# Linear attention on one core: the keys' bias moves to TensorE, one masked block to ScalarE and GpSimd, and three pieces of work change their slot

## The chip, the cores and the metric

One core of a Trainium2 chip runs the whole program. The metric is the device time of one execution in microseconds. The engines named here are TensorE (PE; PEld is its weight load), VectorE (DVE), ScalarE (ACT), GpSimd (POOL) and SyncE (SP), which here only issues transfers.

## What is computed

32 sequences of 128 tokens with 128 features pass through four gated stages: a causal softmax attention, a mixture of 20 experts, a causal linear attention, and a three-layer network with weights of plus and minus one. The change lies in the third stage, `x = x + tanh(g) * linear_attention(layernorm(x), ctx)`. With 16 heads of 8 features:

```python
Q = queries @ Wq + bq;  K = keys @ Wk + bk;  V = values @ Wv + bv
phi = lambda z: elu(z) + 1              # = max(z, 0) + exp(min(z, 0))
# per head, scanned over the tokens t:
S += outer(phi(K[t]), V[t]);  Z += phi(K[t])
out[t] = (phi(Q[t]) @ S) / (phi(Q[t]) * Z + 1e-6)
y = out @ Wo + bo
```

## The kernel before

The stage works on 8 groups of 4 sequences (a tile is 128 x 512). It is not run as a scan: for each place in a head, TensorE forms a block of scores of all keys by all queries, the part above the diagonal is set to zero, and the block weighs the keys' features. A group has 16 such blocks, two in each of 8 slots. In slot `p` the even block `c = 2p` is multiplied by the triangle `triT` by VectorE (`weigh`, L1201), straight out of its PSUM bank, and the odd block `c = 2p + 1` is copied by ScalarE (L645) and then cleared above the diagonal in place by GpSimd (`mask_causal`, L712 for the last column and L714 for the rest). TensorE writes the blocks of slot `p` to the banks of `RING` (L1330) and two slots later multiplies them on (`weigh_keys`, L1717).

Beside the 8 slots of group `g`, the same loop prepares group `n = g + 1`. `attention_schedule` (L214) runs the bodies (n=0), (n=1, g=0), then six in a loop, then (g=7) alone. Each engine has its own written order of work in a slot, and an engine never passes an instruction that waits. The pieces before the change, by slot:

- TensorE: slot 0 transposes the normalised input (L1695, L1311) once `normed` is there; slot 1 projects queries into bank `M1` (L1674) and values into `M0` (L1676); slot 2 the keys into `M1` (L1681, L1321), when queries have left it; slot 4 the output projection of group g-1 into `M1` (`linear_out`, L1756), when `ksum` has been formed; slot 6 the running sums of the keys' features (`key_sums`, L1688).
- VectorE: slot 0 and 1 half a reciprocal each of the denominators (L1183); slot 1 the minimum for queries (L1209); slot 2 the low part of values (L1213) and the normalised output of group g-1 (L1190); slot 3 `keys_biased`, which adds the bias to the keys (L1220, into `ksum`), and `keys_min` (L1227); slot 4 `queries_low` (L1232: `phiQ` and `QS`, both in SBUF, to `QS`); slot 5 the statistics of the next layer norm (`ln_stats`, L889 to L896); slot 6 `add_y4` (L1172) and the denominators (L1178, L1180).
- ScalarE, each behind the slot's copy: slot 0 copies the transposed input (L546); slot 1 `queries_max` (L628) and the high part of values (L633); slot 2 `queries_exp` (L637); slot 3 the high part of queries (`q_hi`, L598); slot 4 the maximum and exponential of the keys (L605, L607); slot 6 places the keys' features (L619); slot 7 applies the layer norm (L369).
- GpSimd, behind the slot's mask: slot 2 adds up `phiQ` (L846); slot 3 adds the output bias to `X` (`xb_add`, L748, a sum of two SBUF tiles); slot 4 `phiK` (L854); slot 5 the power and the shift of the layer norm (`power`, L722 and L724).
- SyncE: stacks the keys' features and values `KS` into `Kst` (4 transfers, after L1213), then `QS` into `Qst` (4 transfers, after L1232). The first scores of the next group wait for them.

`prepare_rest` (L930) makes the constants of the later stages on VectorE, once, at the end of the first stage.

Of the kernel before, what the change touches and what calls it, by code (L numbers as in the profile page):

```python
# [51 lines left out]
NE4 = 8  # L52
BUFS = 3
# [37 lines left out]
def build(nc, a, out):  # L91
    ctx = ExitStack()
    with ctx:
# [60 lines left out]
        ksum = sb("ksum", [T, GB, D])  # L154
# [5 lines left out]
        bo0 = sb("bo0", [T, D]); bo1 = sb("bo1", [T, D]); bk1 = sb("bk1", [T, D])  # L160
        wg1 = sb("wg1", [D, HID]); bg1 = sb("bg1", [2 * HID, 1]); wg2 = sb("wg2", [2 * HID + 1, 2, E])
# [22 lines left out]
        for name in ("x_first x_second x_rest w_keys w_queries w_values w_rest w_wo gates_in "  # L184
# [64 lines left out]
        def gates_of(n, width=1):  # L249

            at = 1 + (n - 1) % 4 if n else 0
            return G4[:, at:at + width, :, :] if width > 1 else G4[:, at, :, :]

# [96 lines left out]
        def _(act):  # L350
# [244 lines left out]
            def linear_group(n, g, u, t):  # L595
# [5 lines left out]
                def k_exp():  # L601
                    act.wait_ge(S["k3_min"], n + 1)
                    if not known(n, 1):
                        act.wait_ge(S["k3_phi"], n)
                    nc.scalar.activation(zmax["k"], ksum[:, :, :].rearrange("t b d -> t (b d)"), ACT.Relu)\  # L605
                      .then_inc(S["k3_max"], 1)
# [28 lines left out]

                def queries_exp():
                    nc.scalar.activation(zexp["q"], zmin["q"], ACT.Exp).then_inc(S["q3_exp"], 1)  # L637

                for p in range(8):
                    if g is not None:  # L640
                        c = 2 * p + 1
                        act.wait_ge(S["p4b_odd"], g * 8 + (p + 1))
                        if not (known(g, 1) and c < NE4):
                            act.wait_ge(S["p4_pv"], g * 16 + (c + 1 - NE4))
                        nc.scalar.copy(E4[c % NE4].rearrange("s i t -> s (i t)"), RING[c % 4][:, :])\  # L645
                          .then_inc(S["p4_cp"], 1)
# [6 lines left out]
                    if p == 1:  # L653
                        queries_max()
                        values_high()
                    if p == 2:
                        queries_exp()
                    if p == 3:
                        q_hi()
                    if p == 4:  # L660
                        k_exp()
# [34 lines left out]
        def _(pool):  # L696
# [142 lines left out]
            def linear_group(n, g, u, t):  # L839
# [17 lines left out]
                for p in range(8):  # L857
                    if g is not None:
                        pool.wait_ge(S["p4_cp"], g * 8 + (p + 1))
                        mask_causal(E4[(2 * p + 1) % NE4]).then_inc(S["p4_aP"], 1)  # L860
                    if p == 2 and n is not None:
                        phi_q()
                    if p == 3 and not known(g, 1) and g is not None:
# [16 lines left out]
        def _(dve):  # L880
# [49 lines left out]
            def prepare_rest():  # L930
# [3 lines left out]
                v.tensor_scalar_mul(bo1[:, :], bo1[:, :], tg[:, 1:2]).then_inc(S["prep_rest"], 1)  # L934

# [256 lines left out]
            def linear_group(n, g, u, t):  # L1192
# [23 lines left out]
                def keys_biased():  # L1216
                    dve.wait_ge(S["k3_ps"], n + 1)
                    if not known(n, 1):
                        dve.wait_ge(S["k3_max"], n)
# [619 lines left out]
```

## Time and profile before

| | us |
|---|---|
| median of 3 runs | 597.21 (597.02 to 601.64) |
| the profiled execution's own time | 599.37 |
| its span, first to last instruction | 597.6 |
| mean granted TensorE clock | 0.956 of full speed |
| busy: PE, DVE, ACT, POOL | 494.3, 471.1, 398.0, 349.1 |

The linear attention takes about 351 to 499 us of the span. A row of the timeline is: start in us from the span's start, duration in us, engine, line, operation, output<-inputs, shapes, count, and in brackets how long the engine sat idle before it and what released it. Two rows of one engine can overlap a little, as an instruction starts while the one before drains; so the cost of an instruction in a full queue is the distance to the next start, which is called its stride here.

### The profile page before, as it was taken

To read this page: it belongs to the slowest core of one execution; us is meant where nothing else is said; L and a number is where in the kernel's file an instruction comes from. 1 tells how busy PE (TensorE), PEld (TensorE's weight loads), DVE (VectorE), ACT (ScalarE), POOL (GpSimd) and SP (SyncE) were. 2 spreads that over 40 slices of the span, in tenths; PEclk is the share of its full clock that TensorE was granted. 3 is DMA by queue.
4 is the path that set the end of the run, shared out by engine and by line. 5 is a ranking of instruction groups with operands and counts; after the bars stand their busy time and mean duration, and the time that the engine had idled before them with its cause. 6 is when DMAs were issued, how large, how long until landed. Compare 5 with 4: busy or idle time off the path is not lost. (4 is left out here: it accounts for less than half of the span.)

```text
span 597.6 us, 16529 instructions
## 1 busy us (share of the span) xinstructions
PE 494.3 (83%) x5874; PEld 283.3 (47%) x5874; DVE 471.1 (79%) x1283; ACT 398.0 (67%) x949; POOL 349.1 (58%) x508
## 2 busy tenths in 40 slices
PE   3676888888876798989989957787777877999996
PEld 1354555555653443434434324454555554555553
DVE  4576878987767769798897975899999988677663
ACT  3324877878888477988968775776676643565561
POOL 6753566665665738887888884667777663001100
PEclk9997999999996899999999996999999967999999
DMA  7366223331101000000000013333333200001001
GB/s 211 77 130 181 54 53 84 91 92 46 35 2 39 1 2 0 2 0 2 1 2 1 1 21 80 79 89 89 88 88 88 70 2 1 19 18 35 18 18 36
DMA packets 30301, 29.07 MB, mean 49 GB/s; under 512 B 4312, under 2 KB 26768, under 8 KB 30240
## 3 DMA queue, kind: packets, MB, share of 16 engines
q1 hardware_dynamic: 28272, 25.84, 17.3%
q0 software_dynamic: 1104, 2.23, 1.6%
q8 instruction: 37, 0.61, 0.4%
q10 hardware_dynamic: 864, 0.20, 0.2%
q14 instruction: 24, 0.20, 0.1%
HBM read 9.11 MB, written 2.10 MB: 19 GB/s over the span
## 5 line engine op out<-in xcount | busy, mean ns | idle before, releaser
L797 POOL TENSOR_SCALAR_AFFINE_SELECT Eq<-Eq 128x512 f32<-128x512 f32 x128 | 80.9, 657 | 61.7 <-ACT Eq L490 61.7
L490 ACT ACTIVATE Eq<-PB 128x512 f32<-128x512 f32 x128 | 69.6, 600 | 23.8 <-PE PB L1430 23.7
L722 POOL TENSOR_TENSOR rstd<-veps,halfneg 128x4 f32<-128x4 f32 x33 | 33.5, 1016 | 78.0 <-DVE veps L896 76.0
L983 DVE TENSOR_REDUCE rowmax<-PA 128x4 f32<-128x512 f32 x86 | 57.0, 685 | 25.1 <-PE PA L1421 15.9
L559 ACT ACTIVATE Eq<-PO,G 128x128 f32<-128x128 f32 x256 | 69.4, 400 | 7.2 <-PE PO L1598 7.2
L828 POOL TENSOR_TENSOR Eq<-Eq 128x512 f32<-128x512 f32 x48 | 59.8, 1269 | 7.9 <-ACT Eq L559 7.4
L369 ACT ACTIVATE xn<-X,shift,rstd 128x128 f32<-128x128 f32 (+1 forms) x132 | 54.3, 489 | 11.4 <-POOL shift L724 11.1
L1463 PE MATMUL PO<-Eq,Vpad 128*32 128x128 f32 x1024 | 46.6, 295 | 13.4 <-ACT Oraw L475 10.5
L1133 DVE SCALAR_TENSOR_TENSOR X<-PA,G,X 128x128 f32<-128x128 f32 x160 | 43.2, 340 | 6.3 <-PE PA L1598 6.1
L1133 DVE SCALAR_TENSOR_TENSOR X<-PB,G,X 128x128 f32<-128x128 f32 x160 | 43.0, 339 | 0.9 <-PE PB L1598 0.4
L1463 PEld LDWEIGHTS PO<-Eq,Vpad 128*32 128x32 f32 x1024 | 24.6, 113 | 26.0 <-POOL Eq L797 6.2
L1413 PE MATMUL PA<-later_keys,later_rows 32*128 32x128 bf16 x344 | 27.8, 234 | 10.2 <-DVE rowmax L983 10.2
L983 DVE TENSOR_REDUCE rowmax<-PO 128x4 f32<-128x512 f32 x42 | 28.7, 684 | 9.0 <-PE PA L1421 8.9
L712 POOL TENSOR_TENSOR Eq<-Eq,triT 128x4 f32<-128x4 f32 x48 | 12.5, 260 | 39.9 <-ACT Eq L645 39.8
L676 ACT ACTIVATE Kst<-PB 128x512 f16<-128x512 f32 x32 | 18.3, 596 | 25.7 <-PE PB L1776 24.2
L1717 PE MATMUL PO<-Eq,Vpad 128*32 128x128 f32 x768 | 33.7, 288 | 1.6 <-POOL Eq L714 1.4
L1421 PE MATMUL PA<-Kst,Qst 32*128 32x128 f16 x344 | 28.1, 235 | 6.0 <-DMA Qst<-mT 2.6
L714 POOL TENSOR_SCALAR_AFFINE_SELECT Eq<-Eq 128x508 f32<-128x508 f32 x48 | 31.3, 651 | 0.0
L676 ACT ACTIVATE Kst<-PA 128x512 f16<-128x512 f32 x32 | 18.6, 599 | 18.3 <-PE PA L1776 17.8
L889 DVE BATCH_NORM_STATS2 stats<-X 128x6 f32<-128x128 f32 (+1 forms) x132 | 28.4, 276 | 1.6 <-POOL shift L724 1.6
L1413 PEld LDWEIGHTS PA<-later_keys,later_rows 32*128 32x128 bf16 x344 | 16.0, 99 | 27.0 <-issue 26.0
L1430 PE MATMUL PB<-Qst,Kst 32*128 32x128 f16 x512 | 26.9, 224 | 2.2 <-ACT Eq L490 2.2
(325 smaller groups left out, 1499.1 us busy)
## 6 DMA issues: line engine op xcount, KB each, us to landing
Kst<-KS SPq DMA_DIRECT2D x64, 128.0 KB, 2.7
Qst<-QS SPq DMA_DIRECT2D x64, 128.0 KB, 2.7
ctxg<-in_ctxT SPq DMA_DIRECT2D x17, 256.0 KB, 3.0
out_x<-X SPq DMA_DIRECT2D x8, 256.0 KB, 2.3
We<-in_We POOLq DMA_DIRECT2D x1, 1280.0 KB, 10.0
X<-in_x SPq DMA_DIRECT2D x2, 256.0 KB, 4.2
Qst<-mT SPq DMA_DIRECT2D x32, 8.0 KB
k<-in_k POOLq DMA_DIRECT2D x1, 256.0 KB, 4.9
```

What stands on the lines that cost most here:

```text
L369: last = nc.scalar.activation(xn[:, b, :], src[:, b, :], ACT.Identity, bias=shift[:, b:b + 1], scale=rstd[:, b:b + 1])
L490: nc.scalar.activation(Eq[c % NE][:, :, :].rearrange("s q t -> s (q t)"), PB[c % 2][:, :], ACT.Exp)\
L559: last = nc.scalar.activation(SB[k][i][:, j * D:(j + 1) * D], SBANKS[i][:, j * D:(j + 1) * D], ACT.Identity, scale=gates_of(g)[:, 2 + i, E ...
L676: nc.scalar.activation(dst[:, f, :], RING[f][:, :], ACT.Relu).then_inc(S[done], 1)
L722: g_.tensor_tensor(rstd[:, :], veps[:, :], halfneg[:, :], ALU.pow).then_inc(S["ln_pow"], 1)
L797: g_.affine_select(out=Eq[c % NE][:, :, :], in_=Eq[c % NE][:, :, :], compare_op=ALU.is_ge, fill=0.0, base=0, pattern=[[0, QUADS], [1, T]], ...
L828: g_.tensor_tensor(SB[k][i], SB[k][i], SB[k - 1][i], ALU.add).then_inc(S["mix_add"], 1)
L983: v.reduce_max(rowmax[:, b, i, :], PA[c % 3][:, :].rearrange("t (q s) -> t q s", q=QUADS), AX.X)\
L1133: mix.later(v.scalar_tensor_tensor(x, ps[:, j * D:(j + 1) * D], gates_of(g)[:, b, EQ * k + j:EQ * k + j + 1], x, ALU.mult, ALU.add))
L1413: mm(PA[(first + j) % 3][:, :].rearrange("t (q s) -> t q s", q=QUADS)[:, :, ROWS * c:ROWS * c + ROWS], later_rows[rows, c * T:c * T + T], ...
L1463: last = mm(PO0[32 * q:32 * q + 32, cols_of(2 * (i // 3) + place)], Vpad[n % BUFS][:, b, PLACES * q + i, :], Eq[c % NE][:, q, :], start=i ...
L1717: last = mm(PO[ug][32 * q:32 * q + 32, cols_of(b)], Vpad[ug][:, b, 4 * q + i, :], E4[m % NE4][:, q, :], start=i == 0, stop=i == PLACES - 1 ...
```

## The change

- `ksum` and `keys_biased` go. The bias is split into three bf16 rows of a tile `BK` (rows 0, 32, 64; the rest zero) in `prepare_rest`, and a bf16 matmul of ones by `BK` (128 x 512 out) opens the accumulation in `M1`, onto which the four key projections add. `keys_min` and `keys_max` read `M1`, and so `linear_out` and the next group's queries wait for both.
- `FULL4 = 1`: the even block of slot 1 is no longer VectorE's. ScalarE copies it and GpSimd masks it, ahead of the odd one; waits count 7 even blocks a group for VectorE and 9 for the other two.
- The queries' chain is a slot sooner: `queries_exp` in slot 1 ahead of `values_high`, `phi_q` in slot 1, `q_hi` in slot 2, `queries_low` in slot 3 ahead of `keys_min`; `keys_max` and `keys_exp` are in slot 3 (were in 4).
- `xb_add` is in slot 2 (was in 3) and `linear_out` in slot 5 (was in 4).

```diff
@@ -250,6 +251,14 @@
 ...
+        def by_vector(g, slots):
+            return g * 7 + slots - (slots > FULL4)
+        def by_scalar(g, slots):
+            return g * 9 + slots + (slots > FULL4)
@@ -598,12 +607,13 @@
 ...
-                def k_exp():
+                def keys_max():
                     act.wait_ge(S["k3_min"], n + 1)
 ...
                         act.wait_ge(S["k3_phi"], n)
-                    nc.scalar.activation(zmax["k"], ksum[:, :, :].rearrange("t b d -> t (b d)"), ACT.Relu)\
-                      .then_inc(S["k3_max"], 1)
+                    nc.scalar.activation(zmax["k"], M1[:, :], ACT.Relu).then_inc(S["k3_max"], 1)
+                def keys_exp():
                     nc.scalar.activation(zexp["k"], zmin["k"], ACT.Exp).then_inc(S["k3_exp"], 1)
@@ -633,17 +643,20 @@
 ...
+                def weights_out(scored, c):
+                    act.wait_ge(S[scored], g * 8 + (c // 2 + 1))
+                    if not (known(g, 1) and c < NE4):
+                        act.wait_ge(S["p4_pv"], g * 16 + (c + 1 - NE4))
+                    nc.scalar.copy(E4[c % NE4].rearrange("s i t -> s (i t)"), RING[c % 4][:, :]).then_inc(S["p4_cp"], 1)
 ...
                     if g is not None:
-                        c = 2 * p + 1
-                        act.wait_ge(S["p4b_odd"], g * 8 + (p + 1))
-                        if not (known(g, 1) and c < NE4):
-                            act.wait_ge(S["p4_pv"], g * 16 + (c + 1 - NE4))
-                        nc.scalar.copy(E4[c % NE4].rearrange("s i t -> s (i t)"), RING[c % 4][:, :])\
-                          .then_inc(S["p4_cp"], 1)
+                        if p == FULL4:
+                            weights_out("p4b_even", 2 * p)
+                        weights_out("p4b_odd", 2 * p + 1)
                     if n is None:
@@ -856,11 +869,14 @@
 ...
                     if g is not None:
-                        pool.wait_ge(S["p4_cp"], g * 8 + (p + 1))
+                        if p == FULL4:
+                            pool.wait_ge(S["p4_cp"], by_scalar(g, p) + 1)
+                            mask_causal(E4[2 * p % NE4]).then_inc(S["p4_aP"], 1)
+                        pool.wait_ge(S["p4_cp"], by_scalar(g, p + 1))
                         mask_causal(E4[(2 * p + 1) % NE4]).then_inc(S["p4_aP"], 1)
-                    if p == 2 and n is not None:
+                    if p == 1 and n is not None:
                         phi_q()
-                    if p == 3 and not known(g, 1) and g is not None:
+                    if p == 2 and not known(g, 1) and g is not None:
                         xb_add(bo1, g - 1, "x3_ready", "p4_xb")
@@ -932,6 +948,16 @@
 ...
+                v.memset(ONES[:, :], 1.0)
+                v.memset(BK[:, :], 0.0)
+                step(v.tensor_copy(bkcut[:, :], bk1[:, :]))
+                v.tensor_copy(BK[0:1, :], bkcut[0:1, :])
+                step(v.tensor_tensor(bk1[:, :], bk1[:, :], bkcut[:, :], ALU.subtract))
+                step(v.tensor_copy(bkcut[:, :], bk1[:, :]))
+                v.tensor_copy(BK[32:33, :], bkcut[32:33, :])
+                step(v.tensor_tensor(bk1[:, :], bk1[:, :], bkcut[:, :], ALU.subtract))
+                v.tensor_copy(BK[64:65, :], bk1[64:65, :]).then_inc(S["prep_rest"], 1)
@@ -1213,19 +1239,11 @@
 ...
-                def keys_biased():
+                def keys_min():
                     dve.wait_ge(S["k3_ps"], n + 1)
                     if not known(n, 1):
-                        dve.wait_ge(S["k3_max"], n)
-                    v.tensor_tensor(ksum[:, :, :], M1[:, :].rearrange("t (b d) -> t b d", b=GB),
-                                    bk1[:, :].unsqueeze(1).broadcast_to([T, GB, D]), ALU.add).then_inc(S["k3_sum"], 1)
-                def keys_min():
-                    dve.wait_ge(S["k3_sum"], n + 1)
-                    if not known(n, 1):
                         dve.wait_ge(S["k3_exp"], n)
-                    v.tensor_scalar_min(zmin["k"], ksum[:, :, :].rearrange("t b d -> t (b d)"), 0.0)\
-                     .then_inc(S["k3_min"], 1)
+                    v.tensor_scalar_min(zmin["k"], M1[:, :], 0.0).then_inc(S["k3_min"], 1)
@@ -1233,19 +1251,17 @@
 ...
                 for p in range(8):
-                    if g is not None:
+                    if g is not None and p != FULL4:
                         weigh(p)
 ...
                     if p == 3 and n is not None:
-                        keys_biased()
+                        queries_low()
                         keys_min()
 ...
                         invert(u, 2 * p, 2 * p + 2)
-                    if p == 4 and n is not None:
-                        queries_low()
                     if before and p == 2:
@@ -1670,7 +1686,8 @@
 ...
                     else:
-                        pe.wait_ge(S["k3_sum"], n)
+                        pe.wait_ge(S["k3_min"], n)
+                        pe.wait_ge(S["k3_max"], n)
                     mm(M1[:, :], Wq1[:, :], xnT[:, :], start=True, stop=True).then_inc(S["q3_ps"], 1)
@@ -1678,7 +1695,12 @@
 ...
                     pe.wait_ge(S["q3_min"], n + 1)
-                    project_by_token(u, Wk1, "k3_ps")
+                    if known(n, 1):
+                        pe.wait_ge(S["prep_rest"], 2)
+                    mm(M1[:, :], ONES[:, :], BK[:, :].unsqueeze(1).broadcast_to([128, GB, D]), start=True, stop=False)
+                    for b in range(GB):
+                        last = mm(M1[:, cols_of(b)], ctxg[u][:, cols_of(b)], Wk1[:, :], start=False, stop=b == GB - 1)
+                    last.then_inc(S["k3_ps"], 1)
@@ -1701,14 +1723,19 @@
 ...
                     if not (known(g, 1) and p < 2):
-                        pe.wait_ge(S["p4_aD"], g * 8 + (p - 1))
-                        pe.wait_ge(S["p4_cp"], g * 8 + (p - 1))
+                        pe.wait_ge(S["p4_aD"], by_vector(g, p - 1))
+                        pe.wait_ge(S["p4_cp"], by_scalar(g, p - 1))
                     place_scores(ug, p)
 ...
                         b, i = m // 4, m % 4
-                        pe.wait_ge(S["p4_aP" if m % 2 else "p4_aD"], g * 8 + (pair + 1))
+                        if m == 2 * FULL4:
+                            pe.wait_ge(S["p4_aP"], by_scalar(g, pair) + 1)
+                        elif m % 2:
+                            pe.wait_ge(S["p4_aP"], by_scalar(g, pair + 1))
+                        else:
+                            pe.wait_ge(S["p4_aD"], by_vector(g, pair + 1))
                         if m == 0:
@@ -1735,7 +1762,7 @@
 ...
                         keys()
-                    if p == 4 and not known(g, 1):
+                    if p == 5 and not known(g, 1):
                         linear_out(g - 1, GROUPS if n is None else n + 1)
```

## Rows read from the trace of the kernel before

**Rows 1.** One steady group: PE, PEld, DVE, ACT, POOL busy (count), clock, DMA share, GB/s.

```profile
430.50:447.00 16.50, 13.41 (x225) 8.76 (x225) 16.14 (x31) 11.43 (x24) 11.85 (x21) 1.00 0.34 79
```

**Rows 2.** The line of queries_min, all eight groups: durations, first and last start.

```profile
L1209 DVE TENSOR_SCALAR XN2T<-M,cols x8: 737/748/752, 352.2 to 466.2; 128x512 f32<-128x512 f32 x8
```

**Rows 3.** Timeline of TensorE, the same group.

```profile
445.92 0.40 PE L1330 MATMUL PB<-Qst,Kst 32*128 32x128 f16 x8 [0.98 <-DMA Qst<-QS]
...
446.88 0.65 PE L1311 MATMUL M<-idf,xn 128*128 128x128 f32 x4
```

**Rows 4.** Timeline of VectorE, the same group.

```profile
433.14 0.74 DVE L1209 TENSOR_SCALAR XN2T<-M,cols 128x512 f32<-128x512 f32 x1
...
435.46 0.63 DVE L1201 TENSOR_TENSOR Eq<-PB,triT 128x512 f32<-128x512 f32 x1
436.00 0.74 DVE L1213 SCALAR_TENSOR_TENSOR KS<-M,cols,KS 128x512 f16<-128x512 f32 x1
436.66 0.68 DVE L1190 TENSOR_TENSOR On<-On,PO 128x512 f32<-128x512 f32 x1
...
437.86 0.68 DVE L1220 TENSOR_TENSOR ksum<-M,bk 128x512 f32<-128x512 f32 x1
438.57 0.68 DVE L1227 TENSOR_SCALAR XN2T<-ksum 128x512 f32<-128x512 f32 x1
...
439.76 1.16 DVE L1232 SCALAR_TENSOR_TENSOR QS<-phiQ,QS 128x512 f16<-128x512 f32 x1
...
442.92 0.67 DVE L896 TENSOR_TENSOR veps<-veps,mv 128x4 f32<-128x4 f32 x1
...
449.62 0.74 DVE L1209 TENSOR_SCALAR XN2T<-M,cols 128x512 f32<-128x512 f32 x1
```

**Rows 5.** Timeline of GpSimd, the same group.

```profile
436.17 0.20 POOL L712 TENSOR_TENSOR Eq<-Eq,triT 128x4 f32<-128x4 f32 x1 [3.17 <-ACT Eq L645]
...
436.92 1.30 POOL L846 TENSOR_TENSOR phiQ<-XN2T 128x512 f32<-128x512 f32 x1
...
438.93 1.45 POOL L748 TENSOR_TENSOR XB<-X,bo 128x512 f32<-128x512 f32 x1
...
441.54 1.29 POOL L854 TENSOR_TENSOR phiK<-XN2T 128x512 f32<-128x512 f32 x1
442.77 0.21 POOL L712 TENSOR_TENSOR Eq<-Eq,triT 128x4 f32<-128x4 f32 x1
...
443.67 1.02 POOL L722 TENSOR_TENSOR rstd<-veps,halfneg 128x4 f32<-128x4 f32 x1
```

**Rows 6.** Timeline of ScalarE, the same group.

```profile
433.92 0.69 ACT L628 ACTIVATE XN2T<-M,cols 128x512 f32<-128x512 f32 x1 [1.79 <-DVE XN2T L1209]
434.50 1.11 ACT L633 ACTIVATE KS<-M,cols 128x1024 f16<-128x1024 f32 x1
435.50 0.59 ACT L645 COPY Eq<-PB 128x512 f32<-128x512 f32 x1
435.96 0.65 ACT L637 ACTIVATE XN2T<-XN2T 128x512 f32<-128x512 f32 x1
...
445.11 1.65 ACT L369 ACTIVATE xn<-X,shift,rstd 128x128 f32 x4
```

**Rows 7.** Timeline of VectorE, the first group alone.

```profile
357.75 0.69 DVE L1232 SCALAR_TENSOR_TENSOR QS<-phiQ,QS 128x512 f16<-128x512 f32 x1 [0.84 <-ACT QS L598]
```

**Rows 8.** Timeline of GpSimd, the first group alone.

```profile
360.30 1.02 POOL L722 TENSOR_TENSOR rstd<-veps,halfneg 128x4 f32<-128x4 f32 x1 [0.17 <-DVE veps L896]
```

**Rows 9.** Timeline of TensorE, the first group alone.

```profile
363.95 1.11 PE L1311 MATMUL M<-idf,xn 128*128 128x128 f32 x4
```

**Rows 10.** Timeline of VectorE, the last group.

```profile
490.96 0.69 DVE L1201 TENSOR_TENSOR Eq<-PA,triT 128x512 f32<-128x512 f32 x1 [2.26 <-PE PA L1330]
```

**Rows 11.** Timeline of VectorE, from prepare_rest on.

```profile
201.24 0.58 DVE L945 TENSOR_TENSOR sc<-sc,sg 128x2 f32<-128x2 f32 x1
...
207.95 0.46 DVE L957 RECIPROCAL rden<-M 128x48 f32<-128x48 f32 x1 [4.12 <-PE M L1535]
```

More of the change, by code:

```diff
@@ L52 @@
 NE4 = 8
+FULL4 = 1
 BUFS = 3
@@ L153, in build @@
         phiK = sb("phiK", [T, GB, D])
-        ksum = sb("ksum", [T, GB, D])
         Wq0 = sb("Wq0", [D, D]); Wk0 = sb("Wk0", [D, D]); Wv0 = sb("Wv0", [D, D]); Wo0 = sb("Wo0", [D, D])
@@ L160, in build @@
         bo0 = sb("bo0", [T, D]); bo1 = sb("bo1", [T, D]); bk1 = sb("bk1", [T, D])
+        bkcut = sb("bkcut", [T, D], BF16); BK = sb("BK", [128, D], BF16); ONES = sb("ONES", [128, T], BF16)
         wg1 = sb("wg1", [D, HID]); bg1 = sb("bg1", [2 * HID, 1]); wg2 = sb("wg2", [2 * HID + 1, 2, E])
@@ L654, in linear_group @@
                         queries_max()
+                        queries_exp()
                         values_high()
                     if p == 2:
-                        queries_exp()
+                        q_hi()
                     if p == 3:
-                        q_hi()
-                    if p == 4:
-                        k_exp()
+                        keys_max()
+                        keys_exp()
                     if p == 6:
@@ L1751, in linear_out @@
                 pe.wait_ge(S["p4_o"], g + 1)
-                pe.wait_ge(S["k3_sum"], keys_read)
+                pe.wait_ge(S["k3_min"], keys_read)
+                pe.wait_ge(S["k3_max"], keys_read)
                 if known(g, 1):
```

2 rows, old and new, of the table S are left out of this document.

## The prediction

> **What bounds the kernel now.** Only the linear attention changes, so I read that stretch: first the windows of a steady group, then when the groups start, then the timeline of each engine in one group. In a group's window VectorE is busy 16.14 of 16.50 us, TensorE 13.41, GpSimd 11.85, ScalarE 11.43 [rows 1]. That looks like a plain VectorE bound. The line of `queries_min` starts eight times between 352.2 and 466.2 us [rows 2]; the two I time lie 16.48 us apart [rows 4], and five such steps leave about 15.8 us for each of the first two.
>
> A full engine need not be the only bound, so I follow one group round a loop, with the start of `queries_min` (433.14) as zero. GpSimd's power of the layer norm starts at 10.53 [rows 5]. ScalarE's layer norm starts 1.44 later (445.11), TensorE's transposes 1.77 after that (446.88), as soon as the norm is done (446.76), and the next `queries_min` 2.74 after those [rows 3, 4, 6]. 10.53 + 1.44 + 1.77 + 2.74 = 16.48: the loop is as long as VectorE's queue. TensorE's wait of 0.98 us for the stacked queries at 445.92 [rows 3] ends before the norm does, so it is not what holds the transposes. Hence taking work from VectorE gains only if the loop through GpSimd gets shorter too. The change must be priced on the loop: power follows the mask of slot 5, that follows `phiK`, that follows the keys' exponential, that follows `keys_min`.
>
> **VectorE's side.** Removed per steady group: `keys_biased`, stride 0.71 (437.86 to 438.57), and one masked block beside a reciprocal, stride 0.54 (as 435.46 to 436.00) [rows 4]. VectorE's own queue would be 16.48 - 1.25 = 15.2 us.
>
> **TensorE's side.** It adds a 128 x 512 bf16 product. No row here is that one; a float32 transposes group, four of 128 columns, takes 0.65 us [rows 3], so I bound it by 0 and 0.65 and take 0.2, nearer the bottom as one pass instead of several. TensorE has 3 us free in a group [rows 1] and the keys are needed only 5 us after they are asked for: cost nothing; 0.2 us a group if that cover went.
>
> **The loop after the change, step by step** (us after `queries_min`; strides from rows 4 to 6):
> - `queries_max` 0.78 (433.92). Its stride is 0.58 (to 434.50), so `queries_exp` is at 1.36 and, with its stride 0.54, `values_high` at 1.90 to 3.01. The copy of slot 2 follows one stride of 1.00 later: 2.90 to 3.49.
> - GpSimd: `phiQ` at about 2.1 (the exponential is done at 2.0) for 1.30. The two masks of slot 1 are ahead of it but done by then, as their copies precede `queries_max`. The mask of slot 2 at 3.55 (a mask starts 0.08 after the copy: 435.50 + 0.59 to 436.17), stride 0.75 (to 436.92). **Then `xb_add` at 4.3, for 1.4: to 5.7.**
> - ScalarE: `q_hi` when `phiQ` is done, 3.4 to 4.5.
> - VectorE: `values_low` must wait for `values_high`: 3.04, then strides 0.66 (`values_low`), 0.6 (output), 0.6 (block of slot 3) put `queries_low` at 4.9; `q_hi` is ready.
> - `queries_low` takes 1.16 us here, but 0.69 in the first group [rows 7], which has no `xb_add`. In the steady group it starts at 439.76 while `xb_add` runs to 440.38, and ends at 440.92, 0.54 after it [rows 4, 5]. So it stands still until GpSimd's instruction ends. Both its inputs are in SBUF. After the change both it and `xb_add` come a slot sooner, and the overlap stays: 4.9 against 4.3 to 5.7. It ends at 5.7 + 0.54 = 6.24.
> - `keys_min`, which used to stand ahead of `queries_low` at 438.57, that is 5.43, is now behind it: **6.16**. Then `keys_max` 0.72 later at 6.88 (a minimum's 0.68 and 0.04), `keys_exp` +0.53 = 7.41. The copy of slot 4 now comes behind it, at 7.93 to 8.51, and GpSimd must mask that block before `phiK`: mask 8.58, `phiK` 9.33 (was 8.40, 441.54).
> - Mask of slot 5 one stride of 1.23 later (441.54 to 442.77), and 0.76 for it: power at 11.35, against 10.53. The last statistic waits for `phiK` as it waits for a mask now (0.67 at 442.92), but is done at about 10.7, ahead of power.
> - The rest as before, 1.44 + 1.77 + 2.74 = 5.95: the next `queries_min` at **17.3 us**, against 16.48. TensorE, from the running sums at about 10.7 (`phiK` and its 1.3), gets to its transposes at 13.6 and waits there for the norm; the queries' transfers start sooner and their wait goes, but it was not what held the loop.
>
> So a steady group is 0.8 us longer, though VectorE does 1.25 us less; its time turns up as idle time, partly before the denominators and partly before `queries_min`. There are five intervals of the full form: 5 x 0.8 = +4.0.
>
> The Trainium skill, SBUF — State Buffer, "Who interferes with whom", says that a VectorE instruction with two inputs in SBUF and a GpSimd instruction that reads SBUF exclude each other for a whole instruction, and whoever issues first has the port. The rows agree (1.16 against 0.69), and by that rule the keys' minimum, which now reads PSUM, is free of it.
>
> **The edges.** First group alone: no `xb_add` (nothing stands in the way of `queries_low`, 0.69), but `keys_min` now waits for `queries_low`, which starts only when `q_hi` is done, 357.75 [rows 7]. It then starts at 358.36, `keys_exp` ends at about 360.2 and `phiK` runs to 361.6; the last of the statistics, two inputs in SBUF again, is ready at 360.3 and would have to wait for it, so power is at 361.9 instead of 360.30 [rows 8]. The norm that follows (360.30 + 1.44 + 1.65 = 363.4) had 0.5 us to spare before the transposes at 363.95 [rows 9]: +1.0 rounded. Second interval: without `xb_add` `keys_min` is at about 5.1, by the sum above power is at 10.3 and the next start at 16.3 against 15.8: +0.5.
>
> Last group: one masked block less on VectorE (-0.54), and `linear_out` behind the scores of slot 5 takes away most of the 2.26 us that VectorE waited for them [rows 10]. The projection then holds those of slot 6, so I count 0.7 of it; the start is 0.35 late. Together -0.9.
>
> `prepare_rest`: nine small instructions more on VectorE. Even one of 128 x 2 takes 0.58 beside GpSimd's masks [rows 11], so together they take up to 9 x 0.6 = 5.4 us, and nothing that counts if the idle time behind them hides all: VectorE stands still for 4.12 us soon after [rows 11]. But the eight transposes it waits for there need `add_y`, which is queued behind the new instructions, and take two times 1.11 us at half the clock [rows 9]; so only 4.1 - 2.2 = 1.9 us are hidden. I take 2.4 for the nine, as the small ones between will find GpSimd idle more often: +0.5, range 0 to +3.5.
>
> **Sum.** +4.0 + 1.0 + 0.5 - 0.9 + 0.5 = +5.1 us: the profiled execution's 599.4 would be 604.5. It stands 2.2 above the median of the runs, so the median goes from 597.2 to 602.3, 0.9% slower.
>
> **Rivals.**
> 1. *`queries_low` doesn't meet `xb_add`.* For it: they meet by 0.6 us only, and a mask or the values' part half a microsecond off would part them. Against: four engines' strides repeat within 0.1. Then `keys_min` is at 5.48, power at 10.67, a group 16.6: +0.1 x 5, in sum 0.5 + 1.0 + 0.5 - 0.9 + 0.5 = +1.6: 598.8.
> 2. *VectorE's queue is the true bound, and the kernel is faster.* VectorE is 98% busy [rows 1] and the loop would be slack. Its place is the steady group, its price -1.25 x 5 = -6.3; with no cost in the first two, -0.9 + 0.5: 590.5. It decides if power starts by about 9.3 us after `queries_min`. Against: power starts at 10.53 now, and I find no step that leaves that path, only steps added.
> 3. *TensorE loses its clock.* It would wait about 1 us twice in a group. In the first group, where the products ran at half the granted clock, transposes took 1.11 instead of 0.65 [rows 3, 9]. If the pieces from transposes to `queries_min` (2.74) were to take 1.2 more in five groups: +6 on top, 608.3. Against: the clock of a steady group is 1.00 with 3 us idle in it [rows 1].
> 4. *The small instructions of `prepare_rest` all wait, and the first attention's end with them:* +3 instead of +0.5: 604.8.
>
> **Chances.** The forecast's case 0.47; rival 1 0.2; rival 2 0.12; rival 3 0.08; rival 4 0.13. Within 1% (591.2 to 603.2, about what a measurement tells from no change) lie most of the forecast's case (0.38), rival 1 and a little of rival 2: 0.60. Faster by more: most of rival 2, 0.10. Slower by more: the rest, 0.30. The likeliest case alone is 600 to 604.5; the range of 8 in 10 takes in rival 1 and 4 and the edge of rival 2: 593 to 606.
>
> **What would show it.** Right: `queries_min` about 17.3 us apart in the steady groups; VectorE's busy time per group about 15, with idle time before the denominators and before `queries_min`; `queries_low` longer than 1.1 us behind `xb_add`; power more than 11 us after `queries_min`; no wait of TensorE for the queries' stack; transposes started by the layer norm. Wrong: groups 15.2 to 16 us apart, or power no later than 10.5. A last group shorter by about 1 us, and TensorE's second stage starting by 0.5 us or more later, would show the edges.

## The result and the profile after

The changed kernel takes 605.27 us (median of 20 executions, 603.58 to 608.0), the kernel before in the same comparison 600.5 (20, 597.02 to 604.37). The ratio is 1.0081, with a 95% interval of 1.006 to 1.0102: slower by 0.8%. Executions more than 1.5% above the fastest of their kernel are left out of every ratio in this document. The profiled execution took 608.0 us, its span is 606.0 against 597.6.

The line of `queries_min` (L1235 now), which [rows 2] shows for before:

```profile
L1235 DVE TENSOR_SCALAR XN2T<-M,cols x8: 750/751/752, 353.7 to 474.6; 128x512 f32<-128x512 f32 x8
```

From first to last start it is 120.9 us instead of 114.0. The timeline gives each of the eight starts; the intervals are, in us:

| | n0-n1 | n1-n2 | n2 to n7, five intervals | mean of the five |
|---|---|---|---|---|
| before | 15.64 | 15.69 | 16.56, 16.49, 16.55, 16.48, 16.56 | 16.53 |
| after | 15.99 | 19.62 | 16.98, 17.17, 16.98, 17.15, 16.97 | 17.05 |

So the steady groups cost 5 x 0.52 = 2.6 us, the second interval 3.9, the first 0.35; the first start is 1.5 later, and from the last start to the end there is no difference (131.44 and 131.42). That is 8.4 us, the difference of the two spans. The 1.5 us can't be laid on the change: the last reciprocal ahead of the new instructions of `prepare_rest` already starts at 193.95 instead of 192.05. One interval alone holds nearly half; it is taken up below, as these are two single executions and the medians differ by 4.8 only.

Windows of a steady group, which answers to [rows 1], and of the interval n1 to n2 (us; busy and count of PE, PEld, DVE, ACT, POOL; granted clock; DMA share; GB/s):

```profile
440.44:457.59 17.15, 14.00 (x226) 8.67 (x225) 15.66 (x28) 11.88 (x24) 12.52 (x24) 1.00 0.31 76
369.69:389.31 19.62, 17.74 (x218) 10.57 (x218) 12.53 (x25) 11.93 (x24) 11.13 (x22) 0.69 0.29 69
```

In the steady group VectorE's busy share has fallen from 98% to 91%: work went, and the group became longer. TensorE's clock was full there, and 0.69 in the other interval.

The same steady group by engine, with `queries_min` at 440.44, beside [rows 3 to 6]. VectorE:

```profile
440.44 0.75 DVE L1235 TENSOR_SCALAR XN2T<-M,cols 128x512 f32<-128x512 f32 x1 [0.92 <-PE M L1691]
...
443.47 0.75 DVE L1239 SCALAR_TENSOR_TENSOR KS<-M,cols,KS 128x512 f16<-128x512 f32 x1
...
445.33 1.23 DVE L1250 SCALAR_TENSOR_TENSOR QS<-phiQ,QS 128x512 f16<-128x512 f32 x1
446.49 0.68 DVE L1246 TENSOR_SCALAR XN2T<-M 128x512 f32<-128x512 f32 x1
...
449.67 1.27 DVE L912 TENSOR_TENSOR veps<-veps,mv 128x4 f32<-128x4 f32 x1
```

GpSimd:

```profile
444.74 1.27 POOL L761 TENSOR_TENSOR XB<-X,bo 128x512 f32<-128x512 f32 x1
445.96 0.66 POOL L725 TENSOR_TENSOR Oraw<-Oraw,triT 128x4 f32<-128x4 f32 x1
...
448.87 0.20 POOL L725 TENSOR_TENSOR Eq<-Eq,triT 128x4 f32<-128x4 f32 x1 [1.66 <-ACT Eq L650]
...
449.62 1.29 POOL L867 TENSOR_TENSOR phiK<-XN2T 128x512 f32<-128x512 f32 x1
450.85 0.22 POOL L725 TENSOR_TENSOR Eq<-Eq,triT 128x4 f32<-128x4 f32 x1
...
451.60 1.04 POOL L735 TENSOR_TENSOR rstd<-veps,halfneg 128x4 f32<-128x4 f32 x1
```

ScalarE and TensorE:

```profile
447.69 0.62 ACT L617 ACTIVATE XN2T<-XN2T 128x512 f32<-128x512 f32 x1
448.21 0.58 ACT L650 COPY Eq<-PB 128x512 f32<-128x512 f32 x1
```

```profile
437.79 0.66 PE L1327 MATMUL M<-idf,xn 128*128 128x128 f32 x4 [0.45 <-ACT xn L378]
...
442.10 0.39 PE L1700 MATMUL M<-BK,ONES 128*128 128x512 bf16 x1
```

Read as a loop, in us after `queries_min`: `xb_add` starts at 4.30 and ends at 5.57; `queries_low` starts at 4.89, in the middle of it, and is not through before 6.12, 0.55 after it. `keys_min`, which was at 5.43 and is now behind it, starts at 6.05. The keys' exponential ends at 7.87, the copy of slot 4 at 8.35, GpSimd masks it from 8.43 on and adds up `phiK` at 9.18 (was 8.40). GpSimd stood idle 1.66 us before that mask. Power is at 11.16 (was 10.53; 10.4 to 10.6 over the groups of the kernel before). The last statistic (L912) takes 1.27 us where it took 0.67: it ends with `phiK`, and before power. The broadcast bias takes TensorE 0.39 us, but the key projections start 0.22 after it, so its stride is 0.22. The layer norm is still what its transposes wait for (0.45 us before the ones at 437.79), and VectorE now waits 0.92 us for the queries.

### The profile page after: what moved, and what is told of

It is laid out like the page before. It is cut to its first block, busy times and chain, and to the rows that moved or that the text cites. A ratio compares the mean times of both kernels' runs of the same rounds, so it can differ in the third digit from the quotient of the medians.

```text
span 606.0 us, 16568 instructions
## 1 busy us (share of the span) xinstructions
PE 507.7 (84%) x5882; PEld 288.1 (48%) x5882; DVE 467.9 (77%) x1276; ACT 402.0 (66%) x957; POOL 354.9 (59%) x524
## 4 chain that ended last, share of the span: by engine, by line
PE 48%; DVE 20%; issue 10%; POOL 10%; ACT 9%; SPq 1%; DMA 1%; ACTq 0%; POOLq 0%; DVEq 0%
DVE X L1159 6%; PE PO L1479 4%; PE PB L1803 3%; PE M L1327 2%; PE PB L1804 2%; PE PA L1804 2%; PE PA L1803 2%; POOL Eq L727 2%; DVE rowmax L1009 2%; ACT xn L378 2%; PE M L1491 2%; PE PA L1429 2%; PE M L1691 2%; PE M L1499 2%; PE M L1551 1%
## 5 line engine op out<-in xcount | busy, mean ns | idle before, releaser
L1479 PE MATMUL PO<-Eq,Vpad 128*32 128x128 f32 x1024 | 48.3, 304 | 12.7 <-ACT Oraw L484 10.4
L727 POOL TENSOR_SCALAR_AFFINE_SELECT Eq<-Eq 128x508 f32<-128x508 f32 x56 | 37.2, 665 | 0.0
L1744 PE MATMUL PO<-Eq,Vpad 128*32 128x128 f32 x768 | 35.9, 294 | 1.1 <-POOL Eq L727 1.1
L689 ACT ACTIVATE Kst<-PA 128x512 f16<-128x512 f32 x32 | 18.5, 598 | 17.8 <-PE PA L1804 17.8
```

The lines of the kernel that those rows point to most:

```text
L689: nc.scalar.activation(dst[:, f, :], RING[f][:, :], ACT.Relu).then_inc(S[done], 1)
L727: return g_.affine_select(out=e[:, :, 0:T - 1], in_=e[:, :, 0:T - 1], compare_op=ALU.is_ge, fill=0.0, base=0, pattern=[[0, PLACES], [1, T ...
L1479: last = mm(PO0[32 * q:32 * q + 32, cols_of(2 * (i // 3) + place)], Vpad[n % BUFS][:, b, PLACES * q + i, :], Eq[c % NE][:, q, :], start=i ...
L1744: last = mm(PO[ug][32 * q:32 * q + 32, cols_of(b)], Vpad[ug][:, b, 4 * q + i, :], E4[m % NE4][:, q, :], start=i == 0, stop=i == PLACES - 1 ...
```

## The experiments

Where a ratio is given it is to the kernel before on the same chip, with its 95% interval. As TensorE's clock dropped now and then in single groups, in all kernels, the spacing of `queries_min` in the groups with a full clock is the sharper measure, and the times after `queries_min` are the sharpest: up to `phiK` they repeated within 0.05 us from one steady group to the next (0.15 in the combined kernel), and power within 0.05 in the changed kernel and 0.25 in the kernel before.

**1. The order on VectorE.** In the changed kernel:

```diff
                     if p == 3 and n is not None:
-                        queries_low()
                         keys_min()
+                        queries_low()
```

> The changed kernel with one swap: on VectorE keys_min stands ahead of queries_low in slot 3. Theory (the loop through GpSimd: keys_min, keys' exponential, phiK, mask, power sets the group): keys_min starts 1.15 us sooner after queries_min (about 4.9 instead of 6.05), power at about 10.1 instead of 11.16, and the five steady groups fall from 17.05 to about 16.0 us each; 5 us less than the changed kernel, a ratio to the kernel before of about 0.999. Rival (the groups got longer because TensorE or ScalarE has more to do, not by the order on VectorE): spacing stays at 17.0, ratio 1.008. Rival (VectorE's queue alone): spacing stays too, since VectorE's work is the same.

VectorE, with `queries_min` at 439.42:

```profile
444.31 0.68 DVE L1246 TENSOR_SCALAR XN2T<-M 128x512 f32<-128x512 f32 x1
444.91 0.68 DVE L1250 SCALAR_TENSOR_TENSOR QS<-phiQ,QS 128x512 f16<-128x512 f32 x1
```

`keys_min` is at 4.89, and `queries_low` at 5.49 now starts just as `xb_add` (at 4.30 for 1.27) is ending, so it takes 0.68. Power is at 10.05. The two groups with a full clock are 15.85 and 16.02 us apart: the order of two instructions is worth 1.1 us a group, as the loop has it and neither rival. About half of it is the standstill, which experiment 2 prices by itself. But the ratio is 1.0027 (0.9993 to 1.0061), not 0.999: in its profile TensorE's clock fell in three of the five steady groups (17.17, 18.76 and 17.18 us). That execution took 606.5 us and is not among the seven in the ratio; their mean granted clock was 0.934, that of the 26 of the kernel before beside them 0.945. One of those groups:

```profile
411.68 0.66 PE L1744 MATMUL PO<-Oraw,Vpad 128*32 128x128 f32 x8 [1.01 <-POOL Oraw L727]
412.26 2.08 PE L1784 MATMUL M<-Wo,On 128*128 128x128 f32 x8
```

The output projection, which takes 1.13 us at the full clock, took 2.08 (eight matmuls with their output in one group), after TensorE had waited 1.0 for a mask.

**2. `xb_add` back in slot 3.** In the changed kernel:

```diff
-                    if p == 2 and not known(g, 1) and g is not None:
+                    if p == 3 and not known(g, 1) and g is not None:
                         xb_add(bo1, g - 1, "x3_ready", "p4_xb")
```

> The changed kernel with xb_add back in GpSimd's slot 3, behind that slot's mask. Theory (queries_low stands still while xb_add runs): queries_low takes 0.69 us again instead of 1.23, keys_min starts at 5.5 instead of 6.05 after queries_min, a steady group is about 16.5 instead of 17.05: 2.7 us less than the changed kernel, ratio about 1.003 to 1.004. Rival (queries_low is long for its own sake, or beside any mask): 1.1 to 1.2 us and no change of the spacing, ratio 1.008.

```profile
439.35 0.68 DVE L1250 SCALAR_TENSOR_TENSOR QS<-phiQ,QS 128x512 f16<-128x512 f32 x1
439.95 0.69 DVE L1246 TENSOR_SCALAR XN2T<-M 128x512 f32<-128x512 f32 x1
```

`queries_low` takes 0.68, still at 4.9, and beside it GpSimd has nothing but the mask of slot 3, whose first part takes 0.63 instead of 0.20. `keys_min` is at 5.49, power at 10.6, the spacing 16.43 to 16.63, mean 16.51. So the standstill is `xb_add`'s doing and costs 0.54 us a group. The ratio is 1.0007 (0.9974 to 1.004), somewhat better than expected.

**3. The constants alone.** In the kernel before, the nine instructions of `prepare_rest`, into tiles that nothing reads:

```diff
+                v.memset(ONES[:, :], 1.0)
+                v.memset(BK[:, :], 0.0)
+                step(v.tensor_copy(bkcut[:, :], bk1[:, :]))
 ...
+                v.tensor_copy(BK[64:65, :], bkS[64:65, :]).then_inc(S["prep_rest"], 1)
```

> The kernel before with only the nine constant-making instructions of prepare_rest added (their tiles are read by nothing). Theory (they lie in VectorE's idle time): VectorE's wait before by_token falls from 4.1 to about 1.5 to 2 us, the time rises by 0 to 0.5 us, ratio 1.000 to 1.001. Rival (they delay add_y and so the transposes of the last output, and GpSimd's masks): +2 to 3.5 us, ratio 1.003 to 1.006. The steady spacing of the linear groups stays at 16.5 in both.

Three of those instructions in the changed kernel, and the reciprocal that follows:

```profile
198.60 1.11 DVE L954 CAST bkcut<-bk 128x128 bf16<-128x128 f32 x1
...
201.07 0.64 DVE L958 COPY BK<-bkcut 1x128 bf16<-1x128 bf16 x1
...
202.44 0.22 DVE L960 CAST BK<-bk 1x128 bf16<-1x128 f32 x1
...
210.20 0.46 DVE L983 RECIPROCAL rden<-M 128x48 f32<-128x48 f32 x1 [2.12 <-PE M L1551]
```

All nine are 4.2 us of VectorE (from 198.44 to 202.69), some of them slowed by GpSimd's work beside them (a copy to `BK` takes 0.52 and 0.64 beside a mask here, and took 0.18 with GpSimd idle in the second profile of this experiment), and the wait of 4.12 us [rows 11] has become 2.12. What they cost is read from one reciprocal of this line to the next, the first ahead of them and the second behind. The kernel before, then this experiment:

```profile
192.05 0.46 DVE L957 RECIPROCAL rden<-M 128x48 f32<-128x48 f32 x1 [2.60 <-PE M L1535]
```

```profile
192.33 0.46 DVE L968 RECIPROCAL rden<-M 128x48 f32<-128x48 f32 x1 [2.68 <-PE M L1546]
...
208.63 0.46 DVE L968 RECIPROCAL rden<-M 128x48 f32<-128x48 f32 x1 [2.12 <-PE M L1546]
```

It is 16.30 us instead of 15.90 [rows 11]: 0.40 later. The ten profiles with the nine instructions have 16.25 to 16.32 seven times and 16.96 to 17.04 three times, so the cost there is 0.4 us, or 1.1. But the ratio is 1.0063 (1.0029 to 1.0097), more than that: in its profile the second interval is 19.53 us with the clock down, and the steady ones are 16.64 in the mean instead of 16.53.

**4. The bias alone.** In the kernel before (edits of the change that belong to it, and the constants):

```diff
-                        keys_biased()
                         keys_min()
 ...
-                    project_by_token(u, Wk1, "k3_ps")
+                    mm(M1[:, :], ONES[:, :], BK[:, :].unsqueeze(1).broadcast_to([128, GB, D]), start=True, stop=False)
+                    for b in range(GB):
+                        last = mm(M1[:, cols_of(b)], ctxg[u][:, cols_of(b)], Wk1[:, :], start=False, stop=b == GB - 1)
 ...
-                    if p == 4 and not known(g, 1):
+                    if p == 5 and not known(g, 1):
                         linear_out(g - 1, GROUPS if n is None else n + 1)
```

> The kernel before with the bias part alone: keys' bias as a bf16 product ahead of the key projections, keys_biased gone from VectorE, linear_out in slot 5 (it must now wait for the keys' maximum, which is in slot 4). Masked blocks, queries' chain and xb_add stay as before. Theory (the loop is held by GpSimd's queue: mask, xb_add, mask, phiK, mask, power): VectorE loses 0.71 us a group and keys_min comes sooner, but phiK still waits for GpSimd, so the spacing stays at 16.4 to 16.5 and the 0.7 us become idle time; ratio 0.998 to 1.001. Rival (VectorE's queue is the bound): spacing 15.8, 3.5 us faster, ratio 0.994.

VectorE and GpSimd, with `queries_min` at 436.56:

```profile
441.27 0.68 DVE L1230 TENSOR_SCALAR XN2T<-M 128x512 f32<-128x512 f32 x1
...
442.76 1.40 DVE L1234 SCALAR_TENSOR_TENSOR QS<-phiQ,QS 128x512 f16<-128x512 f32 x1 [0.22 <-ACT QS L598]
```

```profile
442.34 1.27 POOL L748 TENSOR_TENSOR XB<-X,bo 128x512 f32<-128x512 f32 x1
443.56 0.66 POOL L712 TENSOR_TENSOR Eq<-Eq,triT 128x4 f32<-128x4 f32 x1
...
444.77 1.29 POOL L854 TENSOR_TENSOR phiK<-XN2T 128x512 f32<-128x512 f32 x1
```

`keys_min` is 0.7 us sooner, at 4.71, and `phiK` at 8.21 only 0.2: GpSimd goes from `xb_add` to a mask that takes 0.66 instead of 0.20 for its first part, to the second part and to `phiK` without a pause. The spacing is 16.22 to 16.38 where the clock is full. VectorE saves 0.71 us a group and the group 0.25; in this group VectorE is busy 15.22 of 16.27 us, where it was 16.12 of 16.48, so most of what it saved is idle time. Its queue was not the only bound before, and the loop through GpSimd's queue is the other. The ratio, 1.006 (1.002 to 1.0099), was expected lower; two of the steady intervals are 18.59 and 18.42 with the clock down, and the constants are in it.

**5. The masked block back to VectorE.** The changed kernel with `FULL4` taken out of every engine's order and of the counts:

```diff
-                    if g is not None and p != FULL4:
+                    if g is not None:
                         weigh(p)
 ...
-                        if p == FULL4:
-                            weights_out("p4b_even", 2 * p)
```

> The changed kernel with the even block of slot 1 back on VectorE (copied and masked by ScalarE and GpSimd no more). Theory (the loop through keys_min and GpSimd sets the group, VectorE has about 1 us of slack in it): spacing of the steady groups stays at 17.0 to 17.1 us although VectorE has 0.55 us more to do a group, and VectorE's wait before queries_min falls from 0.9 to about 0.4. Rival (ScalarE's and GpSimd's extra block is what made the groups longer): spacing 16.5 or less, ratio 1.003 or below. Rival (VectorE is the bound): spacing 17.6.

VectorE, at the end of a steady group of 17.14 us:

```profile
457.95 0.75 DVE L1230 TENSOR_SCALAR XN2T<-M,cols 128x512 f32<-128x512 f32 x1 [0.52 <-PE M L1686]
```

Where the clock was full the spacing is 17.14 and 17.01, and VectorE's waits ahead of those two `queries_min` 0.52 and 0.37 instead of 1.06 and 0.92. The 0.54 us came out of idle time. The three other steady groups, with the clock down in part, are 17.43, 17.59 and 18.62. Ratio 1.0076 (1.0038 to 1.0114). This part of the change gains and costs nothing in a steady group.

**6. Moves together.** The changed kernel with three moves: the swap of 1, and on GpSimd

```diff
+                    if p == 1 and not known(g, 1) and g is not None:
+                        xb_add(bo1, g - 1, "x3_ready", "p4_xb")
                     if p == 1 and n is not None:
                         phi_q()
-                    if p == 2 and not known(g, 1) and g is not None:
-                        xb_add(bo1, g - 1, "x3_ready", "p4_xb")
-                    if p == 4 and n is not None:
+                    if p == 3 and n is not None:
                         phi_k()
```

> The changed kernel with keys_min ahead of queries_low, xb_add in GpSimd's slot 1 (where it idles) ahead of phi_q, and phiK in slot 3, ahead of the mask of slot 4. Theory: keys_min at 4.9 us after queries_min, phiK at 6.8 instead of 9.2, power at 9.6 instead of 11.2, steady spacing 15.4 to 15.6 us where TensorE keeps its clock; against the kernel before that is -5 us, ratio about 0.992 if its clock is as steady as there, 1.000 if it drops in two groups as in the swap alone. Rival (another engine is the bound behind that loop): spacing stays at or above 15.9.

GpSimd, then TensorE, with `queries_min` at 433.63:

```profile
434.33 1.28 POOL L761 TENSOR_TENSOR XB<-X,bo 128x512 f32<-128x512 f32 x1
...
440.43 1.30 POOL L867 TENSOR_TENSOR phiK<-XN2T 128x512 f32<-128x512 f32 x1 [0.99 <-ACT XN2T L617]
...
443.21 1.01 POOL L735 TENSOR_TENSOR rstd<-veps,halfneg 128x4 f32<-128x4 f32 x1
```

```profile
442.53 0.42 PE L1744 MATMUL PO<-Eq,Vpad 128*32 128x128 f32 x8 [0.74 <-POOL Eq L727]
```

and ScalarE's copy of slot 7, which stands ahead of the layer norm:

```profile
444.51 0.58 ACT L650 COPY Oraw<-PA 128x512 f32<-128x512 f32 x1 [1.56 <-PE PA L1346]
```

`xb_add` now lies where GpSimd had idled, `phiK` is at 6.80 and power at 9.58, as expected (6.95 and 9.7 in every other group). The spacing is 15.88 in the mean, all five between 15.86 and 15.91: better than the swap alone, not the 15.5 expected, because the mask of slot 4 is now late for TensorE (0.74 us), and with it the running sums, the scores behind them, the copy of slot 7 and the layer norm. The ratio is 0.9906 (0.9868 to 0.9943): 594.44 us, the fastest here, 1.7% below the changed kernel by the quotient of the two ratios.

**7. One move in the kernel before**: `xb_add` from slot 3 to slot 1 (the line of 2, with `p == 3` made `p == 1`).

> The kernel before with one move: xb_add in GpSimd's slot 1 instead of 3. Theory (in the kernel before phiK waited for GpSimd's queue behind xb_add, and queries_low stood still for it): queries_low 0.69 us instead of 1.16, phiK at 7.7 to 7.8 instead of 8.40 after queries_min, power at about 10.0, spacing 16.0 instead of 16.5: 2.5 us less, ratio 0.996. Rival (VectorE's queue of 16.5 us holds the group for itself and xb_add plays no part): spacing 16.4 to 16.5, ratio 1.000.

```profile
431.65 1.26 POOL L748 TENSOR_TENSOR XB<-X,bo 128x512 f32<-128x512 f32 x1
...
439.62 1.29 POOL L854 TENSOR_TENSOR phiK<-XN2T 128x512 f32<-128x512 f32 x1
```

and on VectorE:

```profile
438.32 0.68 DVE L1232 SCALAR_TENSOR_TENSOR QS<-phiQ,QS 128x512 f16<-128x512 f32 x1
```

With `queries_min` at 431.70, `phiK` is at 7.92 (was 8.40), `queries_low` takes 0.68 (was 1.16), power is at 9.93, and the spacing is 15.93 to 16.16, mean 16.04. Nothing was taken from any engine. Two things went with the one move, the standstill from VectorE's queue and `xb_add` from GpSimd's queue ahead of `phiK`, each about half a microsecond; this run doesn't tell what either would bring alone. The ratio 0.9969 (0.9919 to 1.0018) lies where it should but doesn't exclude no change.

**8. Two of the three moves** (the swap and `xb_add` in slot 1):

> The combined kernel without its third move: the changed kernel with keys_min ahead of queries_low and xb_add in slot 1, but phiK behind the mask of slot 4 as in the change. Theory (after the swap the loop again runs through the copy and mask of slot 4, phiK, mask, power): phiK at 8.0 after queries_min, power at 10.0, spacing 15.9 to 16.0; in the combined kernel phiK came at 6.8 and yet the spacing was 15.87, since its next limit was the mask of slot 4 ahead of the running sums. So the two should be within 0.1 us a group, and the ratio 0.991 to 0.993. Rival (the move of phiK was what made the combined kernel fast): spacing 16.5, ratio 0.996 or above.

`phiK` at 8.03, power at 10.03, spacing 15.83 to 16.01, mean 15.91: as the loop had it. The move of `phiK` brought power 0.3 to 0.45 us forward and the group only 0.03. The ratio is 0.9946 (0.9913 to 0.9978), a little above what was expected; its profile has 19.6 us with a fallen clock in the second interval, that of the combined kernel 17.25.

**9. How far a profile repeats.** The kernel before again:

> The kernel before, unchanged, once more, for a second profile. Both theories: ratio 1.000 within its interval and steady spacing 16.5 us. The question is the interval from the second to the third queries_min, 15.69 us in the one profile of before and 19.6 in that of the changed kernel. If TensorE's clock comes and goes there by chance, this profile may show 17 to 19.6 us in it too; if it is the change that costs it, it shows 15.7 again.

Ratio 0.9987 (0.9942 to 1.0033). Two windows of its profile:

```profile
367.87:385.14 17.27, 15.27 (x217) 9.38 (x217) 13.08 (x27) 11.51 (x23) 10.34 (x20) 0.82 0.33 78
418.86:435.41 16.55, 13.29 (x225) 8.77 (x224) 15.60 (x30) 11.41 (x23) 11.88 (x21) 1.00 0.34 79
```

Its second interval is 17.27 us with the clock at 0.82, and one steady interval is 17.26; the other four are 16.46 to 16.55. The changed kernel again:

> The changed kernel, unchanged, once more, for a second profile: steady spacing 17.05, ratio 1.008. Open is its second interval, 19.6 us in the first profile with the clock down for part of it: near 19.6 again if its order makes the loss regular, 16 to 18.5 if it is by chance.

Ratio 1.0091 (1.0057 to 1.0126). Its second interval is 18.47, three steady ones are 17.43 to 18.63 with the clock down in part, the two others 17.15 and 16.99. The constants alone again:

> The nine constant-making instructions alone, once more. In the first run they changed the start of the linear attention by 0.2 us only, and 3.8 us went into one interval in which TensorE's clock was down. If that was chance, the ratio is now 1.000 to 1.003 and the second interval may be short; if such a small shift makes the loss of the clock there regular, it is again 1.005 to 1.007 with the second interval near 19.5 us.

Ratio 1.0042 (1.0008 to 1.0076); the second interval is 15.67 this time, with a full clock, and another group lost 0.7. So a fallen clock in a group is not tied to one kernel or one place. The second interval was 15.7 and 17.3 in the kernel before, 19.6 and 18.5 in the changed one. In the profiles of the other experiments the second interval tells the same: in the kernel before and its variants (3 and 7) it was 15.7 twice and 17.3 to 19.5 three times (mean 17.1), in the changed kernel and its variants (1, 2, 5, 6, 8) 17.3 to 19.6 in all seven (mean 18.8); the bias alone had 17.0. The mean granted clock of whole executions was 0.938 (20) and 0.942 (10) in the changed kernel and 0.945 (26) and 0.949 (29) in the kernel before. That the change makes such losses more frequent is likely from these, but not shown: no run changed the clock alone.

## Why the prediction held, and where it was off

The direction and the size of the whole were right: 602.3 from 597.2 is 0.85% more, measured 0.81%. The mechanism in the steady group was right too, but the size of the whole is in good part luck, as the sum at the end shows. Point by point:

- *The bound.* The step that carried the forecast, that the group is a loop through GpSimd, ScalarE and the layer norm as long as VectorE's queue, is shown for the changed kernel by 1, 2 and 5: 0.54 us more work on VectorE moved the group by 0, exchanging two of its instructions by 1.1. For the kernel before it is shown by 4, where 0.71 us less work moved it by 0.25; 7 fits it, but there both queues became shorter. The prediction said what holds `phiK` in the kernel before less exactly: it named the keys' minimum, and it was GpSimd's queue behind `xb_add`. With `keys_min` 0.7 us sooner `phiK` came 0.2 sooner (4), and with `keys_min` where it was and `xb_add` away 0.48 sooner (7).
- *The standstill.* `queries_low` was computed to start at 4.9 and did at 4.89, and to end at 6.24: 6.12. Beside `xb_add` it takes 1.16 to 1.40 us, away from it 0.68, whichever slot it is in (2 and 7), and 0.85 where it starts within a mask (6 and 8). By the Trainium skill (SBUF — State Buffer, "Who interferes with whom") VectorE and GpSimd share one pair of ports; a VectorE instruction with two inputs in SBUF contends for it with a GpSimd instruction that reads SBUF, and the one that has it keeps it to the end of its instruction. These rows agree: `queries_low` starts at 4.89, `xb_add` ends at 5.57, and `queries_low` ends at 6.12.
- *The term that was mis-sized: the steady group, +0.8 each, +4.0 in all.* Measured +0.52, +2.6. Of the 0.3 too much, about 0.15 is `xb_add` itself: 1.4 us was taken after the 1.45 of [rows 5], but it takes 1.27 in its new slot, so it ended 0.13 sooner and `phiK` came 0.15 sooner. The rest is in the piece from power to the next `queries_min`, taken as 5.95 and 5.8 to 6.0 in the two alternating kinds of group, and in 16.48, which was one of the shorter intervals (mean 16.53).
- *The signs on VectorE.* Its busy time was to be about 15 us a group and was 15.6 to 15.7, and the idle time ahead of the denominators did not come. The standstill of the last statistic (1.27 us) stands in its place; the prediction had it wait for `phiK`, but not as busy time. The idle time before `queries_min` came, 0.9 to 1.06. TensorE's wait for the stacked queries went, as forecast, and its bias product has a stride of 0.22, where 0.2 was taken.
- *The first interval, +1.0:* measured +0.35. The last statistic did wait for `phiK`, to 362.68, and power was at 362.76, 9.06 after `queries_min` instead of 8.09: 0.97 later, where the prediction had 1.6. It let `queries_low` wait for `q_hi` as in [rows 7], 5.54 after `queries_min`; but the queries' chain is a slot sooner here too, `queries_low` started at 5.15 and `keys_min` at 5.76. The slack ahead of the transposes took 0.6 of the 0.97, where 0.5 was counted.
- *The second interval, +0.5:* 19.62 instead of 15.69. The sum for it is untested, as the clock was low for half of it; rival 3 had the clock as a danger, but in the steady groups. It appeared in both: in the second profile of the changed kernel three steady groups were 0.4 to 1.7 us longer by it. It appeared in the kernel before as well.
- *The last group, -0.9:* the mechanism is there, the block of slot 5 waits 0.37 us instead of 2.26 [rows 10] and VectorE's first piece of the network's first stage (`Qst<-M,Qst`) starts 30.6 us after the last `queries_min` instead of 32.2, 1.6 sooner. In the first pair of profiles that was lost again by the end; in the second the time from the last `queries_min` to the end was 129.5 against 131.8. Over the seven profiles of the changed kernel and its variants and the five of the kernel before and its own (as in 9) the means are 130.16 and 131.02.
- *`prepare_rest`, +0.5:* the delay there is 0.4 us, in three profiles of ten 1.1 (3). The nine take 4.2 us where 2.4 was counted; the instructions behind them took 1.9 less than before. But the whole kernel with the constants alone is 0.4 to 0.6% slower, 2.5 to 3.8 us. Part is a clock that fell elsewhere and 0.1 us a steady group; why the constants should bring those is open.

Two sums of errors offset. The terms as measured are +2.6 for the steady groups at the full clock, +0.35 for the first, +0.4 for `prepare_rest` and -0.9 for all that follows the last `queries_min`: about 2.5 us, where the forecast had 4.6 for the same four. The medians differ by 4.8. For the other 2.3 us the forecast has only the 0.5 of the second interval; that interval and the lower granted clock (9) are where they most likely lie, and their cause stays open. So that the total agrees to 0.1% is luck.

Rival 2, the faster kernel by VectorE's queue, fell with the result itself, as VectorE waits 0.9 to 1.06 us a group in the changed kernel, and by 4 and 5. Rival 1 is experiment 2, with 16.51 where 16.6 was given.

## What to carry to other kernels

An engine that is 98% busy can stand in a loop of dependences that is just as long; work out both, since only what shortens both brings anything, and a spacing between two equal instructions of consecutive turns measures it better than the total. When a chain is moved a slot sooner, look at what it is put ahead of: here the queries' low part went ahead of the keys' minimum on which a longer chain hangs. An instruction with two SBUF inputs on VectorE and one on GpSimd belong in different slots, best where GpSimd idles.

## What was not expected of the hardware

TensorE's granted clock fell to half (1.2 of 2.4 GHz) for some microseconds in single groups, in every kernel including the one before (in 2, 6, 7 and 8 in the second interval only), and in different groups from one profile to the next: of the five steady groups none and one in the two profiles of the kernel before, none and three in those of the changed one, three in the swap alone (1), two in the bias alone (4), three with the block back (5), none and one in the constants alone (3 and 9), none in 2, 6, 7 and 8. In the case shown under 1 it had waited 1.0 us for a mask before it. Such a group is 0.4 to 2.7 us longer; the longest loses as much as the change costs all five steady groups together. `xb_add` ran 1.27 us when `queries_low` came in the middle of it (experiment 4 and the changed kernel) and 1.45 in the kernel before, where it also met that instruction; what made the difference was not tried. One thing goes with it: it is 1.43 to 1.47 in all profiles in which `keys_min`, reading `ksum` in SBUF, is still running when `xb_add` starts (5.43 to 6.11 and 5.79 us after `queries_min` in [rows 4] and [rows 5]), and 1.26 to 1.29 in all others.
